# Ternary feed-forward: rounding on ScalarE, clamps on GpSimd, down weights turned between the tiles

## The chip, the core and the metric

The program runs on one core of one Trainium2 chip. The metric is device time in microseconds. The core has five engines with a program each: TensorE (PE in the profile; its weight loads are PEld), VectorE (DVE), ScalarE (ACT), GpSimd (POOL) and SyncE (SP), which issues transfers. Each engine takes its instructions in the order in which they are written, and engines wait for one another through semaphores.

## The reference, cut

The model has four layers, each of a cross-attention and a feed-forward, on 4 x 512 tokens of width 256. The last feed-forward is ternary, and all of the change lies in it:

```python
def _weight_quant(w):
    scale = 1.0 / jnp.clip(jnp.mean(jnp.abs(w)), 1e-05)
    wq = jnp.clip(jnp.round(w * scale), -1.0, 1.0) / scale
    return w + jax.lax.stop_gradient(wq - w)
def _act_quant(x):
    scale = 127.0 / jnp.clip(jnp.max(jnp.abs(x), axis=-1, keepdims=True), 1e-05)
    xq = jnp.clip(jnp.round(x * scale), -128.0, 127.0) / scale
    return x + jax.lax.stop_gradient(xq - x)
def _bitlinear(x, w):
    return jnp.einsum('bsi,oi->bso', _act_quant(x), _weight_quant(w))
gate = jax.nn.silu(_bitlinear(x, w_gate))
up = _bitlinear(x, w_up)
return _bitlinear(gate * up, w_down)
...
x = x + _L3_ffn_ref(_layernorm(x, axis=-1), L3_ffn_w_gate, L3_ffn_w_up, L3_ffn_w_down)
```

The three weight matrices are 1024 x 256, 1024 x 256 and 256 x 1024.

## The kernel before, in words

`build` calls the eight sublayers one after the other; `ternary_ffn` (line 2483) is the last. It loads the three weight matrices during its layer norm (`load_weights`, L2493; the norm's result is `xh`) and then has one block with a program for each engine.

The head. ScalarE sums the absolute values of each matrix (L2617), TensorE adds them over the partitions (L2537), and VectorE computes the mean of each matrix, `unit`, and its inverse (L2670, L2671). VectorE then makes the matrices ternary one after the other: scale and add the constant MAGIC, which rounds (L2673), take it off and cut at 1 (L2674), cut at -1 and write bf16 (L2675). It computes the levels of all rows of x (L2678 to L2682), rounds them (L2683, sixteen instructions) and clamps them (L2685, L2686). TensorE turns the weights in six lots of eight blocks (L2548) into banks 1 to 4, and ScalarE and VectorE copy the lots out by turns (L2621, L2689). TensorE waits for all of these copies before it goes on.

The loop runs over 16 tiles t of 128 tokens. TensorE: `gate_up(t)` (L2570: four matmuls for gate, four for up), `turn_x(t+1)` (L2560), `turn_h(t-1)` (L2579: transposes the rounded product `hq`), `down(t-1)` (L2587). ScalarE: `silu(t)` (L2634), `keep_x(t+1)` (L2627), `keep_h(t-1)` (L2641: copies the turned product from its bank to `hqT`). VectorE: `quantize(t)`, which makes the product `hid` of SiLU, up and its scale (L2695), the largest absolute value of each row (L2698), its level (L2699 to L2702) and the rounded and clamped `hq` in three passes (L2703, L2704, L2707); then `add(t-1)` (L2711), which adds the finished tile t-1 to x. SyncE writes each finished tile out (L2531). GpSimd has no program in this block.

Semaphores tie these: `silu(t)` waits for gate(t), the product for SiLU(t) and up(t), `turn_h(t)` for `hq(t)`, `keep_h(t)` for `turn_h(t)`, `down(t)` for `keep_h(t)`, `add(t)` for `down(t)`. The order on each engine is the one written in the code.

Of the kernel before, what the change touches and what calls it, by code (L numbers as in the profile page):

```python
# [21 lines left out]
ALU = mybir.AluOpType  # L22
# [3 lines left out]
P = 128  # L26
# [2456 lines left out]
def ternary_ffn(nc, k, w_gate, w_up, w_down, out):  # L2483
# [3 lines left out]
    with ExitStack() as ctx:  # L2487
# [19 lines left out]
        gate, hid, hround = sb("gate", [P, 2, FF]), sb("hid", [P, 2, FF]), sb("hid_rounded", [P, FF])  # L2507
        hq, hqT = sb("hq", [P, 2, FF], BF16), sb("hqT", [P, 2, FCH, P], BF16)
        hmax, hlevel, hsc = sb("hid_max", [P, 2]), sb("hid_level", [P, 2]), sb("hid_scale", [P, 2])
# [5 lines left out]
        downed, added, stored = sem("downed"), sem("added"), sem("stored")  # L2515
        block = ctx.enter_context(nc.Block())
# [5 lines left out]
        LOTS = len(blocks) // 8  # L2522
# [11 lines left out]
        @block.tensor  # L2534
        def _(pe):
            pe.wait_ge(summed, 3)
            pe.matmul(k.ps[:, 0, 0:3], k.ones[:], sums[:], start=True, stop=True).then_inc(totalled, 1)  # L2537
            for lot in range(LOTS):
                pe.wait_ge(ternary, {"gate": 1, "up": 2, "down": 3}[blocks[8 * lot][0]])
                if lot >= 4:  # L2540
                    if lot % 2 == 0:
                        pe.wait_ge(w_kept_act, lot // 2 - 1)
                    else:
                        pe.wait_ge(w_kept_dve, lot // 2 - 1)
                for m in range(8):
                    n, oc, ic = blocks[8 * lot + m]
                    width = D if n != "down" else FF
                    mm = pe.transpose(bank_bf(1 + lot % 4)[:, m * P:(m + 1) * P],  # L2548
                                      tern[n][:, oc * width + ic * P:oc * width + (ic + 1) * P], k.ident_bf[:])
                mm.then_inc(w_turned, 1)  # L2550
            pe.wait_ge(w_kept_act, (LOTS + 1) // 2)
            pe.wait_ge(w_kept_dve, LOTS // 2)


            def turn_x(t):
                pe.wait_ge(xq_ready, t + 1)
                if t >= 1:
                    pe.wait_ge(xq_kept, t)
                for c in range(DC):
                    mm = pe.transpose(bank_bf(0)[:, c * P:(c + 1) * P], xq[:, t, c * P:(c + 1) * P], k.ident_bf[:])  # L2560
                mm.then_inc(xq_turned, 1)

            def gate_up(t):
                pe.wait_ge(xq_kept, t + 1)
                for w, bank, free, done in ((gT, 1, silued, gated), (uT, 3, multiplied, upped)):
                    if t >= 1:
                        pe.wait_ge(free, t)
                    for s in range(FF // BANK):
                        for c in range(DC):
                            mm = pe.matmul(k.ps[:, bank + s, :], xqT[:, t % 2, c, :], w[:, c, s * BANK:(s + 1) * BANK],  # L2570
                                           start=c == 0, stop=c == DC - 1)
                    mm.then_inc(done, 1)

            def turn_h(t):
                pe.wait_ge(hq_ready, t + 1)
                if t >= 1:
                    pe.wait_ge(hq_kept, t)
                for f in range(FCH):
                    mm = pe.transpose(bank_bf(5)[:, f * P:(f + 1) * P], hq[:, t % 2, f * P:(f + 1) * P], k.ident_bf[:])  # L2579
                mm.then_inc(hq_turned, 1)  # L2580

            def down(t):
                pe.wait_ge(hq_kept, t + 1)
                if t >= 2:
                    pe.wait_ge(added, t - 1)
                for f in range(FCH):
                    mm = pe.matmul(k.ps[:, 6 + t % 2, :D], hqT[:, t % 2, f, :], dT[:, f, :], start=f == 0, stop=f == FCH - 1)  # L2587
                mm.then_inc(downed, 1)

            turn_x(0)  # L2590
            for t in range(TILES + 1):
                if t < TILES:
                    gate_up(t)
                if t + 1 < TILES:
                    turn_x(t + 1)
                if t >= 1:
                    turn_h(t - 1)
                    down(t - 1)
# [8 lines left out]
        def turned_lot(lot):  # L2607
            src = bank_bf(1 + lot % 4)
# [3 lines left out]
        def _(act):  # L2612
# [6 lines left out]
            for lot in range(0, LOTS, 2):  # L2619
# [23 lines left out]

            keep_x(0)
            for t in range(TILES + 1):
                if t < TILES:
                    silu(t)
                if t + 1 < TILES:
                    keep_x(t + 1)
                if t >= 1:  # L2650
                    keep_h(t - 1)

        @block.vector
        def _(dve):
# [17 lines left out]
            for n, name in enumerate(names):  # L2672
# [10 lines left out]
            settle(*[dve.tensor_scalar(rounded[:, t, :], xh[:, t, :], level[:, t:t + 1], MAGIC, ALU.mult, ALU.add)  # L2683
                     for t in range(TILES)])
            settle(dve.tensor_scalar(rounded[:], rounded[:], MAGIC, 127.0, ALU.subtract, ALU.min))  # L2685
            dve.tensor_scalar(xq[:], rounded[:], -128.0, None, ALU.max).then_inc(xq_ready, TILES)  # L2686
            for lot in range(1, LOTS, 2):
                dve.wait_ge(w_turned, lot + 1)
                dve.tensor_copy(keep_weights(lot), turned_lot(lot)).then_inc(w_kept_dve, 1)  # L2689

            def quantize(t):
                u = t % 2
                dve.wait_ge(silued, t + 1)
                dve.wait_ge(upped, t + 1)
                dve.scalar_tensor_tensor(hid[:, u, :], k.ps[:, 3:5, :].rearrange("p a n -> p (a n)"), usc[:, t:t + 1],  # L2695
# [5 lines left out]
                       dve.tensor_scalar(hsc[:, u:u + 1], hmax[:, u:u + 1], unit[:, 2:3], 1.0 / 127.0, ALU.mult, ALU.mult))  # L2701
                settle(dve.tensor_scalar(hlevel[:, u:u + 1], hlevel[:, u:u + 1], 127.0, None, ALU.mult))  # L2702
                settle(dve.tensor_scalar(hround[:], hid[:, u, :], hlevel[:, u:u + 1], MAGIC, ALU.mult, ALU.add))  # L2703
                settle(dve.tensor_scalar(hround[:], hround[:], MAGIC, 127.0, ALU.subtract, ALU.min))  # L2704
                if t >= 2:
                    dve.wait_ge(hq_turned, t - 1)
                dve.tensor_scalar(hq[:, u, :], hround[:], -128.0, None, ALU.max).then_inc(hq_ready, 1)  # L2707

            def add(t):
                dve.wait_ge(downed, t + 1)  # L2710
                dve.scalar_tensor_tensor(k.x[:, t, :], k.ps[:, 6 + t % 2, :D], hsc[:, t % 2:t % 2 + 1], k.x[:, t, :],  # L2711
                                         ALU.mult, ALU.add).then_inc(added, 1)
# [131 lines left out]
```

## Time and profile before

| What | Value |
|---|---|
| median of 3 runs | 3265.92 us (3261.57 to 3266.76) |
| profiled execution | 3272.51 us |
| its span, first to last instruction | 3271.1 us |
| TensorE busy | 2692.8 us (82%) |
| VectorE busy | 2337.6 us (71%) |
| ScalarE busy | 1862.0 us (57%) |
| GpSimd busy | 1293.1 us (40%) |

The shares are means over eight sublayers with different limits. The sublayer that is changed takes the last 150 us of the span, so these shares tell little about it. It is read from windows of its own: how long its loop takes and who is busy there, and from the chain of waits, which lists what ended last, step by step, back from the last instruction. In the chain a line is the engine, the tile that it writes and the line of code; "issue" is time between instructions. In groups by line each row has the operation, its operands with their shapes, how often it ran, the busy time and the mean length of one, and behind the second bar the idle time of its engine ahead of it with what ended it.

### The profile page before, as it was taken

How to read it: one execution, taken by the hardware profiler on the slowest of the kernel's cores; microseconds unless marked ns; L12 is line 12 of the kernel's file. 1: busy time of each engine (PE TensorE's matmuls, PEld its weight loads, DVE VectorE, ACT ScalarE, POOL GpSimd, SP SyncE). 2: the span in 40 equal slices, each digit the busy share in tenths (PEclk: the TensorE clock that was granted, in tenths of full speed). 3: DMA queues.
4: the chain of work that ended last, by engine and by line, in shares of the span. 5: the costliest groups of instructions: out<-in, count | busy, mean ns of one | idle time of the engine just before them, and what ended most of it. 6: DMA issues, size and time to landing. Idle time of an engine off the chain costs nothing. (4 is left out here: it accounts for less than half of the span.)

```text
span 3271.1 us, 52411 instructions
## 1 busy us (share of the span) xinstructions
PE 2692.8 (82%) x17556; PEld 2303.1 (70%) x17564; DVE 2337.6 (71%) x4943; ACT 1862.0 (57%) x3899; POOL 1293.1 (40%) x1164
## 2 busy tenths in 40 slices
PE   7748994699999984799569999999437966999936
PEld 4438994587877873799548888888416955888823
DVE  5435664688888874466568888888585655999978
ACT  1116772477777751577347777777133425899923
POOL 0056886332222225688642222222104735444500
PEclk9959997899999995899879999999658988999968
DMA  4016664000000011676410000000015534333010
GB/s 129 26 53 221 220 222 144 18 14 14 17 14 16 15 33 42 202 225 225 140 30 15 15 15 15 15 15 15 26 34 156 126 66 84 72 78 69 10 41 24
DMA packets 174151, 238.10 MB, mean 73 GB/s; under 512 B 27248, under 2 KB 135016, under 8 KB 173952
## 3 DMA queue, kind: packets, MB, share of 16 engines
q1 hardware_dynamic: 149152, 198.23, 20.9%
q0 software_dynamic: 12288, 25.31, 3.2%
q10 hardware_dynamic: 12512, 12.06, 1.1%
q8 instruction: 107, 1.75, 0.2%
q14 instruction: 92, 0.75, 0.1%
HBM read 172.68 MB, written 45.56 MB: 67 GB/s over the span
## 5 line engine op out<-in xcount | busy, mean ns | idle before, releaser
L555 POOL TENSOR_SCALAR probs<-probs,inv 128x512 f32<-128x512 f32 x256 | 177.2, 692 | 415.5 <-DVE inv L750 415.5
L2385 ACT ACTIVATE banks<-banks,bias 128x256 f32<-128x256 f32 (+1 forms) x432 | 191.8, 477 | 254.2 <-PE banks L2307 254.1
L2460 DVE CAST a_hi<-banks 128x512 fp32r<-128x512 f32 x248 | 171.0, 690 | 228.8 <-ACT banks L2385 227.6
L949 POOL TENSOR_SCALAR probs<-probs,inv 128x1088 f32<-128x1088 f32 x128 | 150.1, 1173 | 461.5 <-DVE inv L1243 461.5
L1427 POOL TENSOR_SCALAR probs<-probs,inv 128x512 f32<-128x512 f32 x256 | 177.3, 693 | 202.4 <-DVE inv L1651 202.4
L745 DVE TENSOR_REDUCE neg_max<-banks 128x1 f32<-128x512 f32 x256 | 175.7, 686 | 97.2 <-PE banks L618 96.6
L1222 DVE TENSOR_TENSOR probsT_lo<-banks,probsT_hi 128x512 fp32r<-128x512 f32 (+1 forms) x320 | 201.4, 634 | 16.1 <-ACT probsT_hi L1142 8.8
L1646 DVE TENSOR_REDUCE neg_max<-banks 128x1 f32<-128x512 f32 x256 | 175.9, 688 | 20.1 <-PE banks L1487 17.3
L1563 ACT ACTIVATE probs<-banks,neg_max 128x512 f32<-128x512 f32 x256 | 178.1, 696 | 19.1 <-DVE neg_max L1646 18.6
L688 ACT ACTIVATE probs<-banks,neg_max 128x512 f32<-128x512 f32 x256 | 176.2, 689 | 22.0 <-DVE neg_max L745 20.1
L1142 ACT ACTIVATE probsT_hi<-banks 128x512 fp32r<-128x512 f32 (+1 forms) x320 | 169.3, 554 | 17.5 <-PE banks L1069 13.6
L2462 DVE TENSOR_TENSOR a_lo<-banks,a_hi 128x512 fp32r<-128x512 f32 x248 | 171.5, 692 | 8.5
L1069 PE MATMUL banks<-ident,probs 128*128 128x128 f32 x1152 | 168.2, 273 | 10.4 <-POOL probs L949 10.4
L740 DVE TENSOR_TENSOR probsT_lo<-banks,probsT_hi 128x512 fp32r<-128x512 f32 x256 | 174.2, 681 | 2.6 <-ACT probsT_hi L680 0.5
L1641 DVE TENSOR_TENSOR probsT_lo<-banks,probsT_hi 128x512 fp32r<-128x512 f32 x256 | 173.6, 678 | 0.7 <-ACT probsT_hi L1555 0.7
L1069 PEld LDWEIGHTS banks<-ident,probs 128*128 128x128 f32 x1152 | 137.4, 141 | 47.8 <-issue 15.6
L1555 ACT ACTIVATE probsT_hi<-banks 128x512 fp32r<-128x512 f32 x256 | 154.3, 603 | 28.5 <-PE banks L1494 28.5
L680 ACT ACTIVATE probsT_hi<-banks 128x512 fp32r<-128x512 f32 x256 | 151.9, 594 | 21.5 <-PE banks L624 21.5
L2250 POOL TENSOR_TENSOR w_lo<-xT,w_hi 128x1024 fp32r<-128x1024 f32 x52 | 124.8, 2400 | 90.3 <-ACT w_hi L2349 90.3
L1226 DVE TENSOR_REDUCE main_max<-banks 128x1 f32<-128x1024 f32 x128 | 155.5, 1215 | 4.2 <-PE banks L1058 4.1
L1494 PE MATMUL banks<-ident,probs 128*128 128x128 f32 x1024 | 154.5, 273 | 0.7 <-DVEq L1604 0.4
L624 PE MATMUL banks<-ident,probs 128*128 128x128 f32 x1024 | 153.7, 272 | 0.0
(418 smaller groups left out, 9740.1 us busy)
## 6 DMA issues: line engine op xcount, KB each, us to landing
first_raw<-in_L_ffn_W SPq DMA_DIRECT2D x32, 1024.0 KB, 6.4
xT<-in_L_ffn_W SPq DMA_DIRECT2D x30, 1024.0 KB, 6.2
first_raw<-in_L_ffn_fc_w SPq DMA_DIRECT2D x24, 1024.0 KB, 7.2
xT<-in_L_ffn_fc_w SPq DMA_DIRECT2D x22, 1024.0 KB, 6.2
rows<-sorted_x SPq DMA_DIRECT2D x46, 256.0 KB, 2.7
sorted_y<-y ACTq DMA_DIRECT2D x46, 256.0 KB, 3.1
k_hi<-k_hi SPq DMA_DIRECT2D x64, 128.0 KB, 2.3
k_hi<-k_hi SPq DMA_DIRECT2D x32, 256.0 KB, 3.4
```

What stands on the lines that cost most here:

```text
L555: pool.tensor_scalar(probs[:, u % PROBS, :], probs[:, u % PROBS, :], inv[:, u % 8:u % 8 + 1], 1.0, ALU.mult, ALU.mult).then_inc(normed, 1)
L688: act.activation(probs[:, u % PROBS, :], k.ps[:, u % S_SETS, :], ACT.Exp, bias=neg_max[:, u % 8:u % 8 + 1], accum_out=den[:, u % 8:u % 8 + ...
L740: dve.tensor_tensor(pT_lo[to], k.ps[:, bank_of(("turn", u)), :].rearrange("p (t q) -> p t q", q=P), pT_hi[to].bitcast(F32), ALU.subtract). ...
L745: dve.tensor_reduce(neg_max[:, u % 8:u % 8 + 1], k.ps[:, u % S_SETS, :], AX.X, ALU.max, negate=True).then_inc(maxed, 1)
L1069: mm = pe.transpose(k.ps[:, bank_of(item), cols], probs[:, v % PROBS, t * P:(t + 1) * P], k.ident[:])
L1222: dve.tensor_tensor(pT_lo[to], src, pT_hi[to].bitcast(F32), ALU.subtract).then_inc(ring_free, 1)
L1427: pool.tensor_scalar(probs[:, u % PROBS, :], probs[:, u % PROBS, :], inv[:, u % 8:u % 8 + 1], 1.0, ALU.mult, ALU.mult).then_inc(normed, 1)
L1563: act.activation(probs[:, u % PROBS, :], k.ps[:, u % S_SETS, :], ACT.Exp, bias=neg_max[:, u % 8:u % 8 + 1], accum_out=den[:, u % 8:u % 8 + ...
L1641: dve.tensor_tensor(pT_lo[to], k.ps[:, bank_of(("turn", u)), :].rearrange("p (t q) -> p t q", q=P), pT_hi[to].bitcast(F32), ALU.subtract). ...
L1646: dve.tensor_reduce(neg_max[:, u % 8:u % 8 + 1], k.ps[:, u % S_SETS, :], AX.X, ALU.max, negate=True).then_inc(maxed, 1)
L2385: op = act.activation(up_of, up_of, act_fn, bias=bias[:, u, f:f + 1])
L2462: dve.tensor_tensor(a_lo[g % RING][:, :EACH * B], up_of, a_hi[g % RING][:, :EACH * B].bitcast(F32), ALU.subtract).then_inc(split_done, 1)
```

## The change

- Rounding of x goes from VectorE (16 instructions) to ScalarE (16, `round_x`, an Identity with scale and a bias of MAGIC); the two clamps of all rows go from VectorE to GpSimd, by tiles (`cut_x`, two instructions of 256 elements each).
- Rounding of the product goes from VectorE to ScalarE (`round_h`), its two clamps to GpSimd (`cut_h`, two instructions of 1024). `hid_rounded` now has two buffers.
- The down weights are made ternary by GpSimd (three instructions of 2048), and TensorE turns them between the first and the second tile. The lots have six banks of their own. TensorE's wait for all copies of the weights is taken apart: gate(0), up(0) and down(0) wait for theirs.
- VectorE computes the levels of x ahead of the ternary gate and up weights, and adds tile t-2 behind the product of tile t, no more t-1.

The diff, cut:

```diff
@@ TensorE
-            for lot in range(LOTS):
-                pe.wait_ge(ternary, {"gate": 1, "up": 2, "down": 3}[blocks[8 * lot][0]])
...
+            def turn_weights(lot):
+                pe.wait_ge(*{"gate": (ternary, 1), "up": (ternary, 2), "down": (down_steps, 3)}[blocks[8 * lot][0]])
...
+            for lot in range(4):
+                turn_weights(lot)
             turn_x(0)
             for t in range(TILES + 1):
                 if t < TILES:
                     gate_up(t)
+                if t == 0:
+                    turn_weights(4)
+                    turn_weights(5)
                 if t + 1 < TILES:
                     turn_x(t + 1)
                 if t >= 1:
                     turn_h(t - 1)
                     down(t - 1)
@@ ScalarE
+            def round_x(t):
+                act.activation(rounded[:, t, :], xh[:, t, :], ACT.Identity, bias=magic[:, 0:1],
+                               scale=level[:, t:t + 1]).then_inc(x_rounded, 1)
...
+            def round_h(t):
+                u = t % 2
+                act.wait_ge(h_level_ready, t + 1)
+                if t >= 2:
+                    act.wait_ge(hq_ready, t - 1)
+                act.activation(hround[:, u, :], hid[:, u, :], ACT.Identity, bias=magic[:, 0:1],
+                               scale=hlevel[:, u:u + 1]).then_inc(h_rounded, 1)
...
+            act.wait_ge(levels, 1)
+            for t in range(TILES // 2):
+                round_x(t)
+            keep_lot(0)
+            for t in range(TILES // 2, TILES):
+                round_x(t)
+            keep_lot(2)
             keep_x(0)
             for t in range(TILES + 1):
                 if t < TILES:
                     silu(t)
+                if t == 0:
+                    keep_lot(4)
                 if t + 1 < TILES:
                     keep_x(t + 1)
+                if t < TILES:
+                    round_h(t)
                 if t >= 1:
                     keep_h(t - 1)
@@ GpSimd
+            def cut_x(t):
+                pool.wait_ge(x_rounded, t + 1)
+                pool.tensor_scalar(rounded[:, t, :], rounded[:, t, :], MAGIC, 127.0, ALU.subtract, ALU.min).then_inc(x_cut, 1)
+                pool.wait_ge(x_cut, t + 1)
+                pool.tensor_scalar(xq[:, t, :], rounded[:, t, :], -128.0, 1.0, ALU.max, ALU.mult).then_inc(xq_ready, 1)
+
+            def cut_h(t):
...
+                pool.tensor_scalar(hround[:, u, :], hround[:, u, :], MAGIC, 127.0, ALU.subtract, ALU.min).then_inc(h_cut, 1)
...
+                pool.tensor_scalar(hq[:, u, :], hround[:, u, :], -128.0, 1.0, ALU.max, ALU.mult).then_inc(hq_ready, 1)
+
+            for t in range(2):
+                cut_x(t)
+            pool.wait_ge(units_ready, 1)
+            pool.tensor_scalar(raw["down"][:], raw["down"][:], per_unit[:, 2:3], MAGIC, ALU.mult, ALU.add).then_inc(down_steps, 1)
...
+            cut_x(2)
+            for t in range(TILES):
+                cut_h(t)
+                if t + 3 < TILES:
+                    cut_x(t + 3)
@@ VectorE
-            for n, name in enumerate(names):
...
+            dve.sem_inc(levels, 1)
+            for n, name in enumerate(names[:2]):
...
-                settle(dve.tensor_scalar(hround[:], hid[:, u, :], hlevel[:, u:u + 1], MAGIC, ALU.mult, ALU.add))
-                settle(dve.tensor_scalar(hround[:], hround[:], MAGIC, 127.0, ALU.subtract, ALU.min))
-                if t >= 2:
-                    dve.wait_ge(hq_turned, t - 1)
-                dve.tensor_scalar(hq[:, u, :], hround[:], -128.0, None, ALU.max).then_inc(hq_ready, 1)
+                dve.tensor_scalar(hlevel[:, u:u + 1], hlevel[:, u:u + 1], 127.0, None, ALU.mult).then_inc(h_level_ready, 1)
...
-            for t in range(TILES + 1):
+            for t in range(TILES + 2):
...
-                if t >= 1:
-                    add(t - 1)
+                if t == 0:
+                    keep_lot(5)
+                if t >= 2:
+                    add(t - 2)
```

ScalarE's program in the loop, before, from SiLU of tile 1 to SiLU of tile 2 (`gate` is SiLU's output, `xqT` the copy of x, `hqT` that of the turned product):

```order
L2634 ACTIVATE gate<-banks,act_gate_scale 128x1024
L2627 ACTIVATE xqT<-banks 128x256
L2641 ACTIVATE hqT<-banks 128x1024
L2634 ACTIVATE gate<-banks,act_gate_scale 128x1024
L2627 ACTIVATE xqT<-banks 128x256
```

The same stretch after the change:

```order
L2646 ACTIVATE gate<-banks,act_gate_scale 128x1024
L2639 ACTIVATE xqT<-banks 128x256
L2661 ACTIVATE hid_rounded<-hid,magic,hid_level 128x1024
L2653 ACTIVATE hqT<-banks 128x1024
L2646 ACTIVATE gate<-banks,act_gate_scale 128x1024
```

The rounding of the tile at hand (tile 1) now stands ahead of the copy of the tile before (tile 0).

TensorE's program around the first tiles, after the change (`tern_down` are the down weights, `hq` the rounded product):

```order
L2547 MATMUL banks<-ident_bf,tern_gate 128x128 x16
L2547 MATMUL banks<-ident_bf,tern_up 128x128 x16
L2556 MATMUL banks<-ident_bf,xq 128x128 x2
L2570 MATMUL banks<-gateT,xqT 128x512 x4
L2570 MATMUL banks<-upT,xqT 128x512 x4
L2547 MATMUL banks<-ident_bf,tern_down 128x128 x16
L2556 MATMUL banks<-ident_bf,xq 128x128 x2
L2570 MATMUL banks<-gateT,xqT 128x512 x4
L2570 MATMUL banks<-upT,xqT 128x512 x4
L2556 MATMUL banks<-ident_bf,xq 128x128 x2
L2579 MATMUL banks<-ident_bf,hq 128x128 x8
L2590 MATMUL banks<-downT,hqT 128x256 x8
```

The down weights' sixteen transposes moved from ahead of the first x to behind the first tile's gate and up; from there on the order is the one of before, with `down` of a tile ahead of gate and up of the tile two later.

## Rows read from the trace of the kernel before

**Rows 1.** Windows of the loop over tiles; columns: stretch, length, busy us, PEclk (clock share), DMA.
```profile
3170.53:3268.64 98.11, 61.77 (x398) 35.81 (x404) 89.03 (x160) 37.56 (x46) 0.00 (x0) 0.88 0.06 21
3182.00:3195.50 13.50, 7.87 (x64) 4.92 (x63) 12.63 (x22) 6.23 (x8) 0.00 (x0) 1.00 0.10 32
3195.60:3198.90 3.30, 3.08 (x12) 1.66 (x12) 3.09 (x8) 0.00 (x0) 0.00 (x0) 0.50 0.00 0
```

**Rows 2.** Chain of waits, one tile of the loop; columns: start us, length us, engine, tile, line.
```profile
3252.40 0.48 DVE x L2711
3252.88 1.20 DVE hid L2695
3254.10 1.23 DVE hid_max L2698
...
3255.85 0.16 DVE hid_level L2702
3256.04 0.77 DVE hid_rounded L2703
3256.83 0.70 DVE hid_rounded L2704
...
3258.17 0.48 DVE x L2711
```

**Rows 3.** Chain of waits, from the first ternary pass to the first gated product.
```profile
3141.51 1.30 DVE raw_gate L2673
...
3149.43 1.30 DVE raw_down L2673
...
3153.38 0.18 DVE act_max L2678
...
3154.36 4.30 DVE rounded L2683 x16
...
3161.10 2.29 DVE xq L2686
3163.39 0.61 DVE gateT L2689
...
3167.22 3.21 PE banks L2570 x7
...
3170.53 1.30 DVE hid L2695
```

**Rows 4.** Groups by line, last sublayer, ScalarE: shapes, xcount, busy us, mean ns, idle before.
```profile
L2634 ACT ACTIVATE gate<-banks,act_gate_scale 128x1024 f32<-128x1024 f32 x16 | 17.8, 1115 | 35.7 <-PE banks L2570 35.7
L2641 ACT ACTIVATE hqT<-banks 128x1024 bf16<-128x1024 bf16 x16 | 16.4, 1023 | 22.2 <-PE banks L2579 22.0
...
L2627 ACT ACTIVATE xqT<-banks 128x256 bf16<-128x256 bf16 x16 | 6.0, 377 | 12.5 <-PE banks L2560 12.5
```

**Rows 5.** Timeline of one tile, TensorE and ScalarE; columns: start, length, line, idle before.
```profile
3248.50 1.05 PE L2587 MATMUL banks<-downT,hqT 128*128 128x256 bf16 x8 [1.11 <-ACT hqT L2641]
...
3249.39 1.03 PE L2570 MATMUL banks<-gateT,xqT 128*128 128x512 bf16 x4
...
3250.45 1.12 ACT L2634 ACTIVATE gate<-banks,act_gate_scale 128x1024 f32<-128x1024 f32 x1 [2.00 <-PE banks L2570]
```

**Rows 6.** Chain of waits, behind the last tile.
```profile
3264.08 1.05 PE banks L2579 x8
...
3266.23 1.90 PE banks L2587 x8
3268.16 0.48 DVE x L2711
```

**Rows 7.** Groups by line of the whole program, GpSimd.
```profile
L1701 POOL TENSOR_TENSOR first_w1lo<-first_raw,first_w1hi 128x1024 fp32r<-128x1024 f32 x6 | 15.0, 2520 | 18.1 <-ACT first_w1hi L1692 18.1
...
L273 POOL TENSOR_SCALAR xh<-x,ln_moments,ln_rstd 128x256 f32<-128x256 f32 x2 | 2.6, 1328 | 21.1 <-DVEq L234 21.1
...
L940 POOL TENSOR_SCALAR wq<-wq 128x1024 f32<-128x1024 f32 x1 | 1.0, 1047 | 5.7 <-POOLq L148 5.7
```

More of the change, by code:

```diff
@@ L2515, in ternary_ffn @@
         downed, added, stored = sem("downed"), sem("added"), sem("stored")
+        levels, x_rounded, x_cut, down_steps = sem("levels"), sem("x_rounded"), sem("x_cut"), sem("down_steps")
+        units_ready, h_level_ready, h_rounded, h_cut = sem("units_ready"), sem("h_level_ready"), sem("h_rounded"), sem("h_cut")
+        filled = sem("filled")
         block = ctx.enter_context(nc.Block())
@@ L2583, in down @@
                 pe.wait_ge(hq_kept, t + 1)
+                if t == 0:
+                    pe.wait_ge(w_kept_act, 3)
+                    pe.wait_ge(w_kept_dve, 3)
                 if t >= 2:
@@ L2618, in _, with keep_lot @@
                                accum_out=sums[:, n:n + 1]).then_inc(summed, 1)
-            for lot in range(0, LOTS, 2):
+            def round_x(t):
+                act.activation(rounded[:, t, :], xh[:, t, :], ACT.Identity, bias=magic[:, 0:1],
+                               scale=level[:, t:t + 1]).then_inc(x_rounded, 1)
+            def keep_lot(lot):
                 act.wait_ge(w_turned, lot + 1)
@@ L2647, in _ @@
                     silu(t)
+                if t == 0:
+                    keep_lot(4)
                 if t + 1 < TILES:
                     keep_x(t + 1)
+                if t < TILES:
+                    round_h(t)
                 if t >= 1:
                     keep_h(t - 1)
+        @block.gpsimd
+        def _(pool):
+            pool.memset(magic[:], MAGIC).then_inc(filled, 1)
+            def cut_x(t):
[4 more added lines that the diff above has]
+            def cut_h(t):
+                u = t % 2
+                pool.wait_ge(h_rounded, t + 1)
+                pool.tensor_scalar(hround[:, u, :], hround[:, u, :], MAGIC, 127.0, ALU.subtract, ALU.min).then_inc(h_cut, 1)
+                pool.wait_ge(h_cut, t + 1)
+                if t >= 2:
+                    pool.wait_ge(hq_turned, t - 1)
+                pool.tensor_scalar(hq[:, u, :], hround[:, u, :], -128.0, 1.0, ALU.max, ALU.mult).then_inc(hq_ready, 1)
[3 more added lines that the diff above has]
+            pool.tensor_scalar(raw["down"][:], raw["down"][:], per_unit[:, 2:3], MAGIC, ALU.mult, ALU.add).then_inc(down_steps, 1)
+            pool.wait_ge(down_steps, 1)
+            pool.tensor_scalar(raw["down"][:], raw["down"][:], MAGIC, 1.0, ALU.subtract, ALU.min).then_inc(down_steps, 1)
+            pool.wait_ge(down_steps, 2)
+            pool.tensor_scalar(tern["down"][:], raw["down"][:], -1.0, 1.0, ALU.max, ALU.mult).then_inc(down_steps, 1)
+            cut_x(2)
[3 more added lines that the diff above has]
+                    cut_x(t + 3)
         @block.vector
@@ L2671, in _ @@
             settle(dve.reciprocal(per_unit[:], unit[:]))
-            for n, name in enumerate(names):
-                settle(dve.tensor_scalar(raw[name][:], raw[name][:], per_unit[:, n:n + 1], MAGIC, ALU.mult, ALU.add))
-                settle(dve.tensor_scalar(raw[name][:], raw[name][:], MAGIC, 1.0, ALU.subtract, ALU.min))
-                settle(dve.tensor_scalar(tern[name][:], raw[name][:], -1.0, None, ALU.max))
-                dve.sem_inc(ternary, 1)
+            dve.sem_inc(units_ready, 1)
             settle(dve.tensor_scalar(amax[:], amax[:], 1e-5, None, ALU.max))
@@ L2682, in _, with keep_lot @@
                    dve.tensor_scalar(usc[:], amax[:], unit[:, 1:2], 1.0 / 127.0, ALU.mult, ALU.mult))
[L2683 to L2687, printed above, removed]
+            dve.sem_inc(levels, 1)
+            for n, name in enumerate(names[:2]):
+                settle(dve.tensor_scalar(raw[name][:], raw[name][:], per_unit[:, n:n + 1], MAGIC, ALU.mult, ALU.add))
+                settle(dve.tensor_scalar(raw[name][:], raw[name][:], MAGIC, 1.0, ALU.subtract, ALU.min))
+                settle(dve.tensor_scalar(tern[name][:], raw[name][:], -1.0, None, ALU.max))
+                dve.sem_inc(ternary, 1)
+            def keep_lot(lot):
                 dve.wait_ge(w_turned, lot + 1)
                 dve.tensor_copy(keep_weights(lot), turned_lot(lot)).then_inc(w_kept_dve, 1)
+            keep_lot(1)
+            keep_lot(3)
             def quantize(t):
```

30 lines of the change are left out of this document (15 added, 15 removed).

## The prediction

> **What bounds the kernel now.** The diff touches only the last sublayer, the ternary feed-forward, so I first read the windows of its token loop and then the chain of waits through it. The loop over 16 tiles of tokens, from the first to the last gated product's end, takes 98.11 us, in which VectorE is busy 89.03, TensorE 61.77, ScalarE 37.56 and GpSimd 0 [rows 1]. In the chain of waits the reader is to see that VectorE follows itself: from one residual add at 3252.40 to the next at 3258.17 is 5.77 us, and in these the chain is on VectorE but for some 0.6 us ahead of the add [rows 2]. A tile needs one product (1.20), one reduction (1.23), four small operations, three passes of rounding and clamping (0.77, 0.70 and about 0.70) and one add (0.48). TensorE's granted clock is 0.88 in the mean; it was 1.00 in most of the loop and 0.50 in some stretches, one of them after TensorE had mostly waited for VectorE's rounded rows [rows 1]. Ahead of the loop, VectorE makes three weight matrices ternary one after the other (3141.51 to 3153.38, the third from 3149.43), then computes the levels (to 3154.36), rounds and clamps all rows of x (to about 3163.4), copies turned weights, and the first product starts at 3170.53 [rows 3]. Nothing of GpSimd is used there.
>
> **Part 1, the head.** VectorE loses the third matrix (3153.38 less 3149.43, 3.95 us) and the rounding of all rows (4.30 and two clamps of 2.29, 8.9 us) [rows 3]. The levels, 0.98 us from 3153.38 to 3154.36, come before the matrices instead of after. So the up matrix is ternary at 3141.51 + 0.98 + 2 x 3.95 = 3150.4. From there the path is what it was from 3163.4, with two lots of transposes in place of the copies that had been queued: before, 3170.53 less 3163.39 = 7.1 us to the first product; now two lots of eight transposes at the low clock (1.05 each [rows 6], 2.0), turning the first x (0.3) and copying it out (0.38 [rows 4]), with the last copies of weights beside that, and eight matmuls, 3.6 (seven took 3.21 [rows 3]): the first product at about 3156.9, 13.6 us earlier. ScalarE's sixteen roundings of x fit in beside: at the price of its 256-element copy, 16 x 0.4 from 3142.5 on, with one copy of weights (1.02) among them, they end near 3150 [rows 4]. GpSimd's first four clamps and the ternary down weights (three passes of 2048 elements) lie beside the up matrix, the first gate and up matmuls and end near 3157, where TensorE turns them between tile 0 and tile 1. What it costs if this cover is gone: GpSimd and VectorE disturb each other. The row of GpSimd that shows it is the layer norm's, 1.33 us for 256 elements while VectorE runs the other tiles, though 1024 elements took 1.05 elsewhere [rows 7]. If VectorE is held once by a GpSimd pass of 2048 elements (twice 1.05), the head gains 11.5; I take **12.5 us gained**, between these ends. The Trainium skill, SBUF — State Buffer, "Who interferes with whom", speaks against this part: a VectorE pass in a two-port mode and a GpSimd instruction exclude each other for the whole of an instruction, and whoever issues first goes on. By that rule VectorE would wait for each of the four clamps (about 0.4 us each, an estimate) and for one long pass, 3.7 us in all, the head would gain 9.9 and the sum below come out 2.6 us higher. The row of 1.33 us agrees that one side waits; it doesn't show how long the other does.
>
> **Part 2, the loop.** VectorE loses its three passes, 2.2 us, and would need 5.77 - 2.2 = 3.6 us for a tile [rows 2]. ScalarE gains one pass of 1024 elements, for which no row of that form exists; the nearest are its SiLU with 1.12 and its copy with 1.02 [rows 4], and I take 1.07. GpSimd gets two passes of 1024 and, in most tiles, two of 256. The nearest row for one pass with constants is 1.05 for 1024 elements; a two-input pass of 1024 took 2.52; the row of 1.33 for 256 would make 5.3 [rows 7]. I take 1.05, as its form (one input, constants) is the nearest, and keep the others for the range: two passes are 2.1 us, at 2.52 each they are 5.0.
>
> None of these engine sums sets the end, because the new pass of ScalarE is put in the middle of its queue. Look at the order: ScalarE has SiLU of tile t, x of tile t+1, **the rounding of tile t, and only then the copy of hqT of tile t-1**. The rounding waits for VectorE's level of this same tile; behind it is queued the copy of hqT(t-1), though its input has long been there. TensorE's queue is unchanged in the loop: down(t-1) stands ahead of gate and up of t+1. So TensorE's down(t-1) waits for that copy, gate(t+1) waits behind down(t-1), SiLU(t+1) waits for gate(t+1), VectorE's product waits for that. This is a closed ring, once around per tile, in which no two links overlap:
> VectorE from product to level, 3.2 us (the product 1.30 where nothing runs ahead of it [rows 3], and 1.91 from the reduction's start at 3254.10 to the level's end at 3256.01 [rows 2]); ScalarE's rounding 1.07; ScalarE's copy of hqT 1.02 [rows 4]; TensorE's down and gate and then SiLU. At the high clock down starts at 3248.50, gate at 3249.39, SiLU at 3250.45 [rows 5]: 1.95, and SiLU itself 1.12. With some 0.2 us of hops, 3.2 + 1.07 + 1.02 + 1.95 + 1.12 + 0.2 = **8.56 us** per tile. At the low clock down takes 1.90 [rows 6] and gate and up 3.21 for seven of eight matmuls [rows 3], about 5.3 together, and up then ends after SiLU: 3.2 + 1.07 + 1.02 + 5.3 + 0.2 = **10.8 us**.
>
> Which clock? Before, the clock fell to 0.50 behind a stretch in which TensorE had been busy 7.87 of 13.50 us, and came back after one in which it was busy 3.08 of 3.30 [rows 1]; its single waits for ScalarE's copy were 1.11 us [rows 5]. Now TensorE stands for some 5 us in each ring (VectorE 3.2, rounding and copy 2.1) and has down, gate and up, some 2.8 us at the high clock, to do in 8.56. I therefore expect the clock to fall in nearly every tile and to come back only during the stretch of down, gate and up: nearer to the low end, **10.0 us**.
>
> GpSimd is not in the ring: it has nearly a whole turn (over 7 us) for the rows of tile t-1, since hqT(t-1) is copied only after the rounding of t. At 2.1 us, or at 5.0, it costs nothing but once, behind the last tile.
>
> **The sum.** The loop was 98.1 us from the first product to the last add. Now it is 15 turns, then the last tile from its product to the add: 3.2 to the level, rounding 1.07, two GpSimd passes 2.2, transposes 1.05, copy 1.03, down 1.90, add 0.48 [rows 6], hops 0.3, together 11.2. So the change is 15 P + 11.2 - 98.1 - 12.5 = 15 P - 99.4: +29 at P = 8.56, **+50.6 at P = 10.0**, +62.6 at P = 10.8. It is made against the profiled execution (3272.51 us, span 3271.1); the median of the runs, 3265.92, is 6.6 lower, and I set the difference on the median: 3316.5 us.
>
> **Rivals.**
> (a) GpSimd becomes the bound. If its clamps cost what the layer norm's row says, 5.2 ns per element, a tile is 2 x 5.3 + 2 x 1.33 = 13.3 us, the last tile 8.5 longer, and the down weights (3 x 10.6) come some 20 us late: 15 x 13.3 + 11.2 + 8.5 - 98.1 - 12.5 + 20 = +129, about 3395 us. For it: that row. Against it: in that row VectorE ran beside it, and the one-input row with constants is 1.05 us for 1024 elements, 1 ns per element [rows 7]. 8%. The Trainium skill, GPSIMD Engine Reference, "Engine selection", sends element-wise work to VectorE, with GpSimd about twice slower for two inputs but roughly at line rate for one; by it this rival would not come. The trace agrees for 2.52 against 1.05 us and doesn't for 1.33.
> (b) No change: TensorE gets through down and gate without standing in the ring. Then a turn is 3.2 + 1.07 + 1.02 + 1.12 + 0.2 = 6.6 us, and 15 x 6.6 - 99.4 = -0.4: about 3266 us. For it: a matmul of another tile could be ready early; against it: TensorE's program has down(t-1) ahead of gate(t+1). 4%.
> (c) Faster: the copy of hqT does not wait behind the rounding in effect, and the ring is open. VectorE's 3.6 us per tile then decides, with ScalarE's sum (1.12 + 0.38 + 1.07 + 1.02 [rows 4]) as large: 15 x 3.6 - 99.4 = -45, about 3220 us. It is faster than before wherever P is below 6.63. For it: each engine's own work is that small; against it: ScalarE takes its instructions in order. 4%.
>
> **How the numbers follow.** The forecast, a closed ring at 8.5 to 10.8 us, has 84%. A measurement of this kernel can tell about 0.2%, 6.5 us, from no change. Slower by more: 84 + 8 = 92%; within: 4%; faster: 4%. Predicted is the likeliest, 3316 us. For the range, the forecast goes from +28 (P = 8.56, head 13.6) to +64 (P = 10.8, head 11.5), 3294 to 3330; I open it to 3288 and 3340 for the unknown rounding pass and for GpSimd at twice its price. Rival (a) lies outside, as do (b) and (c).
>
> **What would show it.** In the changed kernel's profile: the first product at 3157 to 3159 (head); product to product 8.5 to 10.8 us in the loop; VectorE waiting several us in each tile for TensorE or SiLU, ScalarE waiting some 3 us ahead of the rounding, with the copy of hqT directly behind it; TensorE's down waiting for that copy; a lower mean clock in the loop than 0.88; GpSimd's passes of 1024 near 1.05 us with idle time between tiles. I am wrong if GpSimd has no idle time (a), if product to product is under 6.6 us (b, c), or if the copy of hqT starts ahead of the same turn's rounding.

## The result and the profile after

The changed kernel takes 3336.61 us (median of 4 runs, 3334.0 to 3339.33) against 3266.34 before: the ratio is 1.0215, with a 95% interval from 1.0200 to 1.0229. It is slower by 70 us, where 50.6 were forecast; the time lies inside the predicted range of 3288 to 3340 us, 3.4 us below its end. The profiled execution's span is 3335.5 us.

The page of the changed kernel, its span and busy time by engine:

```profile
span 3335.5 us, 52458 instructions
...
PE 2715.1 (81%) x17556; PEld 2313.1 (69%) x17564; DVE 2290.9 (69%) x4874; ACT 1889.6 (57%) x3931; POOL 1466.8 (44%) x1232
```

VectorE's busy time is down by 46.7 us and GpSimd's is up by 173.7, and the whole is longer, so engine sums explain nothing here. The windows show the place: the whole loop over tiles, first product to last add, and its regular part, product 3 to product 15 (columns as in [rows 1]).

```profile
3154.48:3332.94 178.46, 85.29 (x415) 46.73 (x422) 56.49 (x113) 56.56 (x63) 157.17 (x62) 0.65 0.03 11
3193.53:3316.39 122.86, 62.88 (x304) 34.06 (x310) 41.72 (x84) 42.41 (x48) 111.59 (x47) 0.67 0.04 13
```

The loop went from 98.11 us [rows 1] to 178.46. In the regular part 12 turns take 122.86 us, 10.24 each, and VectorE, which had bound the loop, is busy in a third of it. TensorE's granted clock is 0.67, where it was 0.88. GpSimd is busy in 111.59 of 122.86 us, which looks as if it were the bound; the loop's last turns and the experiments below say that it isn't.

One turn of that part, in order of time:

```profile
3224.24 1.28 DVE L2763 SCALAR_TENSOR_TENSOR hid<-banks,act_up_scale,gate 128x1024 f32<-128x1024 f32 x1 [6.62 <-ACT gate L2646]
...
3227.30 0.15 DVE L2770 TENSOR_SCALAR hid_level<-hid_level 128x1 f32<-128x1 f32 x1
...
3227.49 1.24 ACT L2661 ACTIVATE hid_rounded<-hid,magic,hid_level 128x1024 f32<-128x1024 f32 x1 [3.02 <-DVE hid_level L2770]
...
3228.64 1.00 ACT L2653 ACTIVATE hqT<-banks 128x1024 bf16<-128x1024 bf16 x1
3228.81 3.64 POOL L2698 TENSOR_SCALAR hid_rounded<-hid_rounded 128x1024 f32<-128x1024 f32 x1 [0.56 <-ACT hid_rounded L2661]
...
3229.70 1.89 PE L2590 MATMUL banks<-downT,hqT 128*128 128x256 bf16 x8 [2.95 <-ACT hqT L2653]
...
3231.38 1.91 PE L2570 MATMUL banks<-gateT,xqT 128*128 128x512 bf16 x4
...
3233.33 1.11 ACT L2646 ACTIVATE gate<-banks,act_gate_scale 128x1024 f32<-128x1024 f32 x1 [3.68 <-PE banks L2570]
...
3234.47 1.28 DVE L2763 SCALAR_TENSOR_TENSOR hid<-banks,act_up_scale,gate 128x1024 f32<-128x1024 f32 x1 [6.63 <-ACT gate L2646]
```

This is the ring, link by link: product (3224.24), level (to 3227.45), rounding on ScalarE (3227.49), the copy of hqT directly behind it (3228.64), down (3229.70), gate (3231.38), SiLU (3233.33), next product (3234.47): 10.23 us. In brackets, VectorE waits 6.63 us for SiLU and TensorE 2.95 us for the copy. Down and gate run at the low clock (1.89 and 1.91; 1.05 and 1.03 in [rows 5]).

The chain of waits, around the first tiles and behind the last one:

```profile
3137.85 0.17 DVE unit L2735
...
3148.92 1.97 POOL raw_down L2707
...
3150.96 7.10 POOL raw_down L2709
...
3158.13 7.10 POOL tern_down L2711
...
3165.28 1.89 PE banks L2547 x16
...
3307.85 2.84 issue
...
3310.73 3.65 POOL hid_rounded L2698
...
3318.09 2.84 issue
...
3320.97 3.64 POOL hid_rounded L2698
...
3328.38 1.05 PE banks L2579 x8
...
3330.54 1.90 PE banks L2590 x8
...
3332.46 0.48 DVE x L2774
```

From `unit` to the first product it is now 3137.85 to 3154.48, 16.63 us; before it was 29.4 (3141.1 to 3170.53, the chain's first row of [rows 3] is just behind `unit`). But GpSimd's second and third pass over the down weights take 7.10 each, so TensorE turns them only at 3165.28, and tile 1 waits: the steps from product to product are 17.08, 11.75, and then 10.22 to 10.25. Behind the last tile GpSimd's passes of 3.64 stand open, too.

Between these two places the chain runs along GpSimd's four passes, with some 0.5 us of "issue" in each turn; in the timeline of the turn above that gap, 0.56 us, ends with ScalarE's rounding. By the chain alone GpSimd would seem to be the bound. The last turns speak against it: no rows of x are left for GpSimd there, it has two passes in place of four and stands for 2.84 us, and product to product is still 10.23 and 10.24.

The groups of the last sublayer that answer to [rows 4] and [rows 7]:

```profile
L2702 POOL TENSOR_SCALAR hq<-hid_rounded 128x1024 bf16<-128x1024 f32 x16 | 58.2, 3637 | 1.3
L2698 POOL TENSOR_SCALAR hid_rounded<-hid_rounded 128x1024 f32<-128x1024 f32 x16 | 58.2, 3637 | 13.0 <-ACT hid_rounded L2661 12.8
...
L2763 DVE SCALAR_TENSOR_TENSOR hid<-banks,act_up_scale,gate 128x1024 f32<-128x1024 f32 x16 | 20.5, 1283 | 102.5 <-ACT gate L2646 94.6 <-PE banks L2570 7.9
...
L2661 ACT ACTIVATE hid_rounded<-hid,magic,hid_level 128x1024 f32<-128x1024 f32 x16 | 19.8, 1239 | 45.3 <-DVE hid_level L2770 45.3
```

GpSimd's clamps of 1024 elements take 3.64 us each, 3.5 times the 1.05 of [rows 7] that the sum used. ScalarE's rounding takes 1.24, not 1.07. VectorE's products wait 102.5 us in all, 94.6 of it for SiLU.

### The profile page after: what moved, and what is told of

Same layout as the page of the kernel before. It is cut to its first block and busy times, and to the rows that moved or that the text cites. A ratio compares the mean times of both kernels' runs of the same rounds, so it can differ in the third digit from the quotient of the medians.

```text
span 3335.5 us, 52458 instructions
## 1 busy us (share of the span) xinstructions
PE 2715.1 (81%) x17556; PEld 2313.1 (69%) x17564; DVE 2290.9 (69%) x4874; ACT 1889.6 (57%) x3931; POOL 1466.8 (44%) x1232
## 5 line engine op out<-in xcount | busy, mean ns | idle before, releaser
L1069 PE MATMUL banks<-ident,probs 128*128 128x128 f32 x1152 | 169.0, 274 | 10.2 <-POOL probs L949 10.2
```

The costliest lines, as they stand in the source:

```text
L1069: mm = pe.transpose(k.ps[:, bank_of(item), cols], probs[:, v % PROBS, t * P:(t + 1) * P], k.ident[:])
```

## The experiments

Two theories stood against each other. **Ring**: the rounding of tile t ahead of the copy of hqT(t-1) on ScalarE closes a chain around the engines, and the length of that chain is the time per tile. **GpSimd**: four passes of 3.64, 3.64, 1.08 and 1.08 us, with hops 9.7, nearly fill each turn and set its length. Four runs went first.

**What a pass of GpSimd costs.** Eleven passes were put into the first stage of the kernel before, in which GpSimd is idle, each waiting for the one ahead:

```diff
+            pool.wait_ge(tried, 1)
+            pool.tensor_scalar(k.xT[:, 0, :1024], k.xT[:, 0, :1024], 1.5, 1.0, ALU.mult, ALU.mult).then_inc(tried, 1)
+            pool.wait_ge(tried, 2)
+            pool.tensor_scalar(k.xT[:, 0, :1024], k.xT[:, 0, :1024], 1.0, -3.0, ALU.mult, ALU.add).then_inc(tried, 1)
+            pool.wait_ge(tried, 3)
+            pool.tensor_scalar(k.xT[:, 0, :1024], k.xT[:, 0, :1024], 3.0, 127.0, ALU.subtract, ALU.min).then_inc(tried, 1)
...
```

> The kernel before, with eleven GpSimd passes added in the first stage, where GpSimd is idle and VectorE runs no pass over two SBUF ports: 1024 f32 elements with constants in the pairs mult-mult, mult-add, subtract-min, max-mult, mult-min, subtract-mult, add-mult, mult-max, one mult-mult to bf16, and 256 elements with two per-row operands as subtract-mult and as mult-add. If the price of 3.64 us per 1024 elements is contention with VectorE, all take about 1.05 us and the 256 ones 0.5. If it is the pair of operations, the pairs with subtract first, min or max take about 3.6 us, mult-mult and mult-add 1.05, and the 256-element subtract-mult about 1.1 to 1.3. Total time as before plus nothing to 15 us.

The groups by line of that run. The lines are, in order, L118 mult-mult, L120 mult-add, L122 subtract-min, L124 max-mult, L126 mult-min, L128 subtract-mult, L130 add-mult, L132 mult-max, L134 mult-mult to bf16, and per row L136 subtract-mult and L138 mult-add; L124 and L128 took 3638 ns, L126 3637 and L132 3641:

```profile
L122 POOL TENSOR_SCALAR xT<-xT 128x1024 f32<-128x1024 f32 x1 | 3.6, 3640 | 0.1
...
L136 POOL TENSOR_SCALAR xT<-xT,ones 128x256 f32<-128x256 f32 x1 | 1.2, 1229 | 0.1
L118 POOL TENSOR_SCALAR xT<-xT 128x1024 f32<-128x1024 f32 x1 | 1.0, 1047 | 0.1
L120 POOL TENSOR_SCALAR xT<-xT 128x1024 f32<-128x1024 f32 x1 | 1.0, 1045 | 0.1
L130 POOL TENSOR_SCALAR xT<-xT 128x1024 f32<-128x1024 f32 x1 | 1.0, 1044 | 0.1
L134 POOL TENSOR_SCALAR xT<-xT 128x1024 bf16<-128x1024 f32 x1 | 1.0, 1044 | 0.1
...
L138 POOL TENSOR_SCALAR xT<-xT,ones 128x256 f32<-128x256 f32 x1 | 0.6, 554 | 0.1
```

It is the pair of operations. With add and mult alone a pass of 1024 takes 1.05 us, to bf16 too; each pair with subtract, min or max takes 3.64. VectorE is no part of it: the pass of L122 ran from 5.08 to 8.72 us of the span, and VectorE did nothing between 2.81 and 9.55. Nearly all of the layer norm's 1.33 us for 256 elements [rows 7] is this price too, as subtract-mult takes 1.23 alone; only 0.1 us can be VectorE's interference, to which I had put it down. The program took 3275.39 us in its one run, inside the expected 15 us.

**Cheap passes alone.** The clamps of rows and products were replaced by passes that only add and multiply; the clamps are left out.

```diff
-pool.tensor_scalar(hround[:, u, :], hround[:, u, :], MAGIC, 127.0, ALU.subtract, ALU.min)
+pool.tensor_scalar(hround[:, u, :], hround[:, u, :], 1.0, -MAGIC, ALU.mult, ALU.add)
-pool.tensor_scalar(hq[:, u, :], hround[:, u, :], -128.0, 1.0, ALU.max, ALU.mult)
+pool.tensor_scalar(hq[:, u, :], hround[:, u, :], 1.0, 1.0, ALU.mult, ALU.mult)
...
```

> The changed kernel with GpSimd's four passes per tile as mult-add and mult-mult; this leaves out the clamps at -128 and 127 of rows and products. Ring theory: product to product stays between 8.6 and 10.8; only the tail (2 x 2.6) and the first tile (2 to 5 us) gain, 3325 to 3331 us. GpSimd theory: product to product falls to 6 or less, 3265 to 3275 us.

3324.41 us, ratio 1.0183 (1.0166 to 1.0200) to before. Windows of product 2 to product 15, and the chain of one turn:

```profile
3171.11:3304.24 133.13, 68.15 (x342) 36.59 (x340) 45.21 (x91) 47.37 (x52) 35.63 (x48) 0.67 0.04 13
```

```profile
3268.74 1.89 PE banks L2590 x8
3270.63 1.72 PE banks L2570 x4
3272.37 1.12 ACT gate L2646
3273.52 1.30 DVE hid L2763
```

13 turns take 133.13 us, again 10.24 each, with GpSimd busy in only 35.63 of them. The GpSimd theory had 6 us or less: it falls. The chain runs through down, gate, SiLU and the product, as the ring says. Of the 12 us gained, 4.7 lie in the first two steps (13.86 and 10.24 in place of 17.08 and 11.75) and about as much behind the last product.

**The order alone.** ScalarE copies hqT(t-1) ahead of the rounding of t:

```diff
-                if t < TILES:
-                    round_h(t)
                 if t >= 1:
                     keep_h(t - 1)
+                if t < TILES:
+                    round_h(t)
```

> The changed kernel with ScalarE's copy of hqT(t-1) ahead of the rounding of t. Ring theory: the ring through down and gate opens; GpSimd with 4 passes of 9.74 us per tile is next: product to product 9.75, 15 x 0.5 = 7 us less, 3329 us, GpSimd without idle time. GpSimd theory (GpSimd alone sets the period): product to product stays at 10.2 and the time at 3336.

3337.55 us, ratio 1.0225 (1.0207 to 1.0243): no gain over the change. Product to product is 10.30 in most turns. Taken alone this is what the GpSimd theory had expected, and the ring theory's 9.75 and 3329 us did not come. The chain of one turn:

```profile
3256.34 3.65 POOL hid_rounded L2698
...
3260.06 3.63 POOL hq L2702
...
3266.00 0.59 issue
...
3266.63 3.65 POOL hid_rounded L2698
```

GpSimd is in the chain, as it was in the changed kernel's, and yet it stands for 0.6 us in each turn. The rounding of t waits, behind the copy of hqT(t-1), for GpSimd's rows of t-1, and GpSimd waits for the rounding of t: a second ring through GpSimd (passes 7.3, transposes 0.65, copy 1.0, rounding 1.2), read from this trace, is about as long as the first. Opening one ring shows nothing while the other is closed.

**Both.** The two edits together, the clamps left out.

> Both edits at once, the same clamps left out. Ring theory: with the ring open and GpSimd cheap, the next ring is SiLU 1.12, product to level 3.2, rounding 1.24 and hops, 5.8 us, so 15 x 4.4 less than the changed kernel and 5 to 10 for tail and first tile: 3260 to 3266 us. GpSimd theory: the same as with cheap passes alone.

3271.42 us, ratio 1.0017 (1.0007 to 1.0027): 65 us less than the change, where each edit alone had given 12 or nothing. The forecast was 3260 to 3266. Product to product is 5.53 us in the shorter turns and 6.1 to 8.4 in the others. TensorE's rows of two neighbouring turns:

```profile
3222.46 1.05 PE L2590 MATMUL banks<-downT,hqT 128*128 128x256 bf16 x8 [1.12 <-ACT hqT L2653]
...
3229.65 1.74 PE L2590 MATMUL banks<-downT,hqT 128*128 128x256 bf16 x8 [1.12 <-ACT hqT L2653]
```

The clock still falls at times (down 1.74 in place of 1.05, behind the same wait of 1.12). That is probably the missing part of the expectation; what makes the clock fall in some turns and not in others is not shown.

Next, the parts of the change were taken apart, and the clock.

**The down weights back on VectorE**, in its idle time ahead of the first product:

```diff
-            pool.tensor_scalar(raw["down"][:], raw["down"][:], per_unit[:, 2:3], MAGIC, ALU.mult, ALU.add)
...
             keep_lot(1)
             keep_lot(3)
+            make_ternary(2)
```

> The changed kernel with one part undone: the down weights are made ternary by VectorE, behind its two copies of weights. If GpSimd's slow passes over the down weights (7.1 us twice) hold up tile 1, the step from the first to the second product falls from 17.1 to about 10.3 and the next from 11.8 to 10.2: 8 to 9 us less, 3328 us. If they were hidden, as predicted, nothing is gained or up to 4 us are lost: 3336 to 3340 us. In both cases the loop's later steps stay at 10.24.

3324.02 us, ratio 1.0176 (1.0159 to 1.0192), 12.6 less than the change. The first three steps are 5.53, 13.16 and 10.13 in place of 17.08, 11.75 and 10.22; the later ones stay near 10.2. The second step is long because TensorE there waits 8.02 us for GpSimd's first two passes over a product. So the down weights on GpSimd were not hidden.

**The head alone**: the loop's rounding and clamps as before on VectorE, `add(t-1)` behind the product of t; the rest as changed.

```diff
-                if t < TILES:
-                    round_h(t)
...
+                settle(dve.tensor_scalar(hround[:, u, :], hid[:, u, :], hlevel[:, u:u + 1], MAGIC, ALU.mult, ALU.add))
+                settle(dve.tensor_scalar(hround[:, u, :], hround[:, u, :], MAGIC, 127.0, ALU.subtract, ALU.min))
...
+                dve.tensor_scalar(hq[:, u, :], hround[:, u, :], -128.0, None, ALU.max).then_inc(hq_ready, 1)
```

> The changed kernel with its loop as before: rounding and clamping of products back on VectorE, the add behind the tile before; x and the down weights as in the change. Gain of the head 12.5 us as predicted, if the down weights are hidden: 3253 us. With tile 1 held up by GpSimd's down weights, first to second product some 17 in place of 5.4, the gain is eaten: 3264 to 3267 us. Later steps 5.8 to 6.4.

3266.42 us, ratio 1.0000 (0.9990 to 1.0009): nothing gained. The first product comes at 3152.72, 16.6 us behind `unit` in place of 29.4, and the second 17.38 us later in place of 5.4. The chain shows who eats the gain:

```profile
3136.08 0.17 DVE unit L2731
...
3147.15 1.97 POOL raw_down L2705
...
3149.18 7.10 POOL raw_down L2707
...
3156.35 7.41 POOL tern_down L2709
```

The third pass over the down weights ends at 3163.76; all that the head gained is waited for there.

**The low clock as a link.** In the version with cheap passes TensorE got ten matmuls without use in each turn, between the transposes of hq and down:

```diff
                     turn_h(t - 1)
+                    if 3 <= t < TILES:
+                        pe.wait_ge(added, t - 2)
+                        for _ in range(10):
+                            pe.matmul(k.ps[:, 6 + (t - 1) % 2, :], xqT[:, t % 2, 0, :], gT[:, 0, :BANK], start=True, stop=True)
                     down(t - 1)
```

> The changed kernel with cheap passes (mult-add and mult-mult, clamps left out), and ten more matmuls of 512 columns per tile on TensorE between the transposes of hq and down, into a bank that is overwritten; their result is not used. They fill TensorE's wait in the ring. If the low clock sets the ring's length, the granted clock goes to 1.00 in the loop and product to product from 10.24 to 8.6 to 8.8: 13 x 1.5 = 20 us less than without them, 3303 us. If the clock is of no account, 10.24 stays and the time is 3324 or more.

3317.58 us, ratio 1.0160 (1.0144 to 1.0175): not what was expected. Product to product stays at 10.0 to 10.2. The mean granted clock from product 2 to product 15 did rise, to 0.83 from the 0.67 of cheap passes alone, but not where the ring needs it: the ten end early, TensorE still waits 3.07 us ahead of down, and down runs at the low clock:

```profile
3237.56 1.88 PE L2590 MATMUL banks<-downT,hqT 128*128 128x256 bf16 x8 [3.07 <-ACT hqT L2657]
```

So with twenty-two, which fill the wait:

> As the run with ten idle matmuls per tile, but with twenty-two, which fill TensorE's wait of 5.2 us in the ring nearly to its end, so that no long wait stands directly ahead of down. If the length of the ring is set by down and gate at the low clock, the granted clock stays at 1.00 in the loop, down takes 1.05 in place of 1.88 and product to product falls from 10.2 to 8.6 to 8.8: 3300 to 3305 us. If the ring's length has another cause, it stays at 10 or more and the time at 3317 or above. The clamps are left out here too, and the added matmuls' result is not used.

3307.72 us, ratio 1.0125 (1.0105 to 1.0146). Windows of product 4 to product 15 and the row of down:

```profile
3199.11:3293.25 94.14, 88.89 (x532) 46.12 (x530) 38.24 (x78) 38.88 (x44) 30.03 (x40) 1.00 0.05 16
```

```profile
3247.36 1.05 PE L2590 MATMUL banks<-downT,hqT 128*128 128x256 bf16 x8 [0.48 <-ACT hqT L2657]
```

The clock stays at 1.00 from the fourth turn on, down takes 1.05, and 11 turns take 94.14 us: 8.56 each, the length that the prediction worked out for the ring at the high clock (the rounding is 0.17 longer than in that sum, and the hops are shorter by as much, as the copy starts 0.1 us ahead of the rounding's end). The first turns are still at 10.3. So of the ring's 10.24 us, 1.68 are the clock and 8.56 the order. That holds with cheap passes: with the clamps of the change GpSimd's 9.7 us would be longer than a ring of 8.56 (an estimate from the two sums; no run has it).

**No ring at all.** ScalarE rounds tile t-1 behind SiLU of t and copies hqT(t-2) behind that; TensorE does down of t-3 and then turns hq of t-2; adds are three tiles behind; VectorE makes the down weights ternary; GpSimd has one cheap pass for x and one for products (the clamps are left out).

```diff
-                if t < TILES:
-                    round_h(t)
-                if t >= 1:
-                    keep_h(t - 1)
+                if 1 <= t <= TILES:
+                    round_h(t - 1)
+                if t >= 2:
+                    keep_h(t - 2)
...
-                if t >= 1:
-                    turn_h(t - 1)
-                    down(t - 1)
+                if t >= 3:
+                    down(t - 3)
+                if 2 <= t < TILES + 2:
+                    turn_h(t - 2)
...
+                pool.tensor_scalar(hq[:, u, :], hround[:, u, :], 1.0, -MAGIC, ALU.mult, ALU.add).then_inc(hq_ready, 1)
```

> A version without any of the rings: ScalarE rounds tile t-1 behind SiLU of t and copies hqT of t-2 behind that; TensorE turns hq of t-2 and does down of t-3; the add is three tiles behind; GpSimd has one mult-add pass per tile of x and of products (the clamps at -128 and 127 are left out; rows scaled by 127 over their own maximum don't reach them), and VectorE makes the down weights ternary. Each engine then needs some 3.7 to 3.9 us per tile: product to product 4 to 4.5, 3225 to 3235 us. If another ring closes, 5.5 or more and 3250 us.

3219.56 us (4 runs, 3212.41 to 3224.13), ratio 0.9855 (0.9836 to 0.9873): 47 us less than before, 117 less than the change, and 5 less than the lower end of what was expected. Windows of product 3 to product 15 and the chain:

```profile
3165.93:3208.22 42.29, 40.73 (x319) 24.79 (x323) 40.64 (x85) 41.74 (x49) 16.59 (x23) 1.00 0.11 35
```

```profile
3179.64 0.47 DVE x L2770
3180.11 1.20 DVE hid L2759
...
3183.16 0.47 DVE x L2770
```

12 turns take 42.29 us, 3.52 each; TensorE, VectorE and ScalarE are all busy in more than 40 of them, the clock is 1.00, and the chain is on VectorE again, from add to product to reduction, with ScalarE close to it (41.74 of 42.29 us).

**The same with the clamps of the change**, nothing left out:

```diff
-pool.tensor_scalar(hq[:, u, :], hround[:, u, :], 1.0, -MAGIC, ALU.mult, ALU.add)
+pool.tensor_scalar(hround[:, u, :], hround[:, u, :], MAGIC, 127.0, ALU.subtract, ALU.min)
+pool.tensor_scalar(hq[:, u, :], hround[:, u, :], -128.0, 1.0, ALU.max, ALU.mult)
...
```

> The version without rings (3219.6 us), with GpSimd's four clamping passes per tile as in the changed kernel, nothing left out. If the price of subtract, min and max on GpSimd is the second limit behind the ring, GpSimd has no idle time and product to product is its sum, 3.64 x 2 + 1.08 x 2 + hops = 9.7 us: 15 x 6.2 + 5 for the tail more than 3219.6, 3315 to 3320 us. If the ring alone was the cause, it stays near 3.6 and 3220 us.

3342.94 us, ratio 1.0230 (1.0210 to 1.0250), 23 more than the upper end of what was expected. Product to product is short twice (4.65 and 3.17), then 11.05 to 12.6 with one of 13.55, longer than GpSimd's 9.7, and GpSimd isn't full: it waited 35.7 us for ScalarE's rounding. TensorE's turning of x in two turns:

```profile
3244.88 0.39 PE L2556 MATMUL banks<-ident_bf,xq 128*128 128x128 bf16 x2 [7.12 <-POOL xq L2694]
...
3256.62 0.39 PE L2556 MATMUL banks<-ident_bf,xq 128*128 128x128 bf16 x2 [6.18 <-POOL xq L2694]
```

TensorE waits 6 to 7 us for x of a coming tile, which GpSimd clamps only behind the product's rows of an earlier tile, and ScalarE's rounding stands behind the copy of that x. With slow passes a third ring closes, through the rows of x: GpSimd's four passes, 9.7 us, then turning and copying x, 0.7, then the rounding, 1.3, in all the 11.74 us between the two rows. It is read from this trace; no run of its own opens it. Shown is that in this order the clamps as they stand (two passes of 3.64 us per product in place of a cheap one) cost the whole gain; a version that keeps them and has an order of its own was not tried.

## Why the prediction was right, and where not

**The ring.** Right. It was read from the order of two queues: rounding of t ahead of hqT(t-1) on ScalarE, down(t-1) ahead of gate(t+1) on TensorE. The period was 10.24 for a forecast of 10.0, between ends of 8.56 and 10.8; it didn't move when GpSimd's passes went from 3.64 to 1.05; and at the high clock it came out at 8.56. That this is the sum to the last digit is luck: a rounding that was priced 0.17 too low and hops that were priced too high cancel.

**The clock.** Right in direction and nearly in size: 0.67 in the regular part, low in down and gate of every turn, back for up. The 10.0 was a choice between two ends and not a sum: the low end had up at the low clock behind gate, while in the trace up runs at the high one (1.07) beside SiLU. The 0.24 us per turn are 3 us in 13 turns.

**The head.** The first product came 12.8 us earlier (29.4 less 16.6), 12.5 were forecast. The number fits better than its reason (its terms as written add up to 3156.7, not 3156.9, too). The prediction took 1.1 us off its 13.6 because a pass of GpSimd would hold VectorE, and named 3.7 us as a possible loss. VectorE's six passes over the gate and up weights lost only some 0.3 us (8.03 from the first start to the last end; 7.77 before). GpSimd lost more: its first three clamps of 256 elements, beside these passes, took 2.18, 2.68 and 2.58 us, and the fourth, behind them, 1.08. That is 4.2 us more than three at 1.08, and it stands ahead of the down weights.

And the step by which "GpSimd's first four clamps and the ternary down weights (three passes of 2048 elements) lie beside the up matrix, the first gate and up matmuls and end near 3157" failed: the down weights ended at 3165.23, and as the last sublayer began 3.25 us earlier in this execution than in the one of before, that is 11.5 us late. The first two steps took 28.8 us in place of 20. Undoing this one part gave 12.6 us back; the head without the loop's changes gave nothing.

**GpSimd's price.** This is the term that was mis-sized: 1.05 us for a clamp of 1024, measured 3.64; for the down weights 2.1 per pass, measured 7.09 for two of the three. I had taken the row nearest in form, mult-mult with constants, over the row of the layer norm, subtract-mult, which I put down to VectorE beside it, and read that row as agreeing that one side waits. It was the operation. The sign that was named, passes near 1.05 us with idle time between tiles, did not come: GpSimd stands for some 0.5 us per turn. In the regular part of the loop the error cost nothing, but that was luck by half a microsecond: the prediction had allowed for a price of about twice, it was 3.5 times, and the ring has room for GpSimd's 9.7 us only because the clock is low in it (8.56 us at the high clock); behind the last tile, 7.3 in place of 2.2 for two passes; in the head, the whole of the gain.

**The sum.** The 70 us lie above the +28 to +64 us that the prediction worked out for its own forecast; they lie in the range only because its end had been opened to 3340 us. In the profile the loop is 178.46 where 161.2 was forecast: 8.8 in the first two steps, 3.1 in the next thirteen, 5.35 in the last tile (16.55 for 11.2). The head is right to 0.3. That makes 17 of the 19.7 us by which the medians' difference passed the forecast; the remainder is no more than what executions differ by (the span starts its last sublayer 3.25 us earlier after than before, and the kernel before took from 3261.57 to 3272.51 us).

**The rivals.** GpSimd as the bound (a) had a price nearer to the measured 3.55 ns per element, 5.2, than the 1.03 of the sum, and missed the bound by half a microsecond per turn: 9.7 against 10.24. No change (b) and faster (c) did not come. That (c), an open ring, is worth some 47 us with cheap passes, the version without rings shows.

## What to carry to other kernels

When a step is moved to another engine, write down that engine's queue and ask what stands behind the step and who waits for that: two queues that each wait for the other's earlier item close a ring, and where it is longer than any engine's sum, its length is the time per tile. Such a ring is opened by moving the step a tile later, in all queues through which it passes; opening one of several rings may show no gain at all. A price is to be taken from a row with the same operation, not only the same shape, and a row that disagrees is worth a run of its own before it is explained away.

## What the runs showed that was not expected

GpSimd's pass over one input costs 1.05 us per 1024 elements with add and mult, and 3.64 as soon as subtract, min or max is one of its two operations; subtracting a constant (subtract-mult) costs 3.5 times as much as adding one (add-mult). The Trainium skill, GPSIMD Engine Reference, "Engine selection", puts one-input operations roughly at line rate. The runs agree for add and mult (1.05 us, about 1 ns per element) and differ for the others (3.64 us). Ten idle matmuls per turn changed the period by next to nothing, though the mean clock rose to 0.83; twenty-two took 1.68 us off. The two runs differ in TensorE's wait directly ahead of down (3.07 and 0.48 us) and in its work per turn; which of these counted is not shown.
